# Eight row tiles of the first graph layer turned by VectorE flips and DMA moves in place of TensorE transposes

**Profiler page.** The page is one execution under the profiler, slowest core; times in us unless marked ns, Lnnn a source line. Parts: engine busy times, 40 slices in busy tenths (PEclk is TensorE's granted clock), DMA queues, the critical chain, the costliest instruction groups (busy, mean ns, idle before and its releaser), DMA issues.

```text
span 2302.6 us, 33774 instructions
## 1 busy us (share of the span) xinstructions
PE 2259.9 (98%) x12815; PEld 1152.3 (50%) x12815; DVE 1420.0 (62%) x2670; ACT 560.9 (24%) x743; POOL 161.5 (7%) x291
## 2 busy tenths in 40 slices
PE   7989999999999999999999999999999999999998
PEld 4545555545555555545554555555555554444443
DVE  5886666554666766676775566666666667433332
ACT  3873333222222122212133221222122223200000
POOL 0001111110000000000000000000000000011110
PEclk9999999999999999999999999999999999999999
DMA  9748868860344444444453044443344445234442
GB/s 367 295 172 278 302 249 290 292 200 1 105 124 126 125 118 126 116 110 118 120 168 107 30 136 125 119 126 110 111 118 118 118 114 159 92 135 141 152 143 78
DMA packets 121517, 347.16 MB, mean 151 GB/s; under 512 B 22078, under 2 KB 55870, under 8 KB 103266
## 3 DMA queue, kind: packets, MB, share of 16 engines
q1 hardware_dynamic: 107170, 298.29, 40.4%
q0 software_dynamic: 14256, 47.62, 6.2%
HBM read 209.67 MB, written 78.49 MB: 125 GB/s over the span
## 4 chain that ended last, share of the span: by engine, by line
PE 87%; DVE 4%; SPq 3%; ACT 2%; issue 2%; DMA 2%; POOL 0%; DVEq 0%; ACTq 0%; POOLq 0%
PE bank L911 46%; PE bank L826 23%; PE bank L797 8%; PE bank L811 5%; PE bank L847 2%; SPq L523 2%; PE bank L863 1%; ACT junk L971 1%; DMA arow<-in_adj 1%; DVE cmax L1413 1%; PE bank L738 1%; DVE deg L1204 1%; ACT arow L1074 0%; PE bank L908 0%; DMA pT<-in_adj 0%
## 5 line engine op out<-in xcount | busy, mean ns | idle before, releaser
L911 PE MATMUL bank<-v,pT 128*128 128x512 f16 x5248 | 1159.7, 379 | 1.6 <-DVE pT L1357 1.1
L911 PEld LDWEIGHTS bank<-v,pT 128*128 128x128 f16 x5248 | 511.5, 98 | 586.3 <-issue 4.3
L826 PE MATMUL bank<-xT,qT 128*128 128x512 f16 (+1 forms) x3168 | 617.4, 354 | 0.5 <-DVE qT L1390 0.5
L826 PEld LDWEIGHTS bank<-xT,qT 128*128 128x128 f16 x3168 | 293.1, 98 | 312.4 <-DVE qT L1390 1.0
L1034 ACT ACTIVATE pT<-columns 128x1408 f16<-128x1408 f32 x80 | 110.2, 1377 | 562.9 <-DMA columns<-blocks 562.9
L797 PE MATMUL bank<-w,xT 128*128 128x512 f16 x1056 | 231.7, 379 | 2.0 <-ACT v L1017 1.2
L1074 ACT ACTIVATE arow<-arow,negmax,const 128x2708 f32<-128x2708 f32 x44 | 116.3, 2643 | 372.5 <-DVE negmax L1431 197.3
L1288 DVE STREAM_TRANSPOSE blocks<-arow 128x2688 f32<-128x2688 f32 x40 | 119.1, 2978 | 120.2 <-ACT arow L1074 120.2
L797 PEld LDWEIGHTS bank<-w,xT 128*128 128x128 f16 x1056 | 102.3, 98 | 127.8 <-issue 7.8
L1413 DVE TENSOR_REDUCE cmax<-arow 128x1 f32<-128x512 f32 (+1 forms) x264 | 158.8, 615 | 2.5
L1366 DVE SCALAR_TENSOR_TENSOR pT<-bank,ascale,pT 128x512 f16<-128x512 f32 x132 | 88.0, 679 | 94.3 <-ACT pT L1056 93.6
(11 more groups left out here) (188 smaller groups left out, 1323.1 us busy)
## 6 DMA issues: line engine op xcount, KB each, us to landing
arow<-in_adj SPq DMA_DIRECT2D x67, 1354.0 KB, 6.5
columns<-blocks SPq DMA_DIRECT2D x640, 88.0 KB, 2.1
turned_adjacency<-pT SPq DMA_DIRECT2D x22, 1376.0 KB, 6.2
pT<-turned_adjacency SPq DMA_DIRECT2D x22, 1376.0 KB, 5.8
x_rows<-xn POOLq DMA_DIRECT2D x66, 256.0 KB, 2.4
x_turned<-xt SPq DMA_DIRECT2D x264, 64.0 KB, 4.6
xr<-x_rows POOLq DMA_DIRECT2D x66, 256.0 KB, 3.1
blocks<-x_turned SPq DMA_DIRECT2D x46, 256.0 KB, 5.4
```

Of the source, the lines that this page charges most:

```text
L826: last = nc.tensor.matmul(b[:, 0:w], qT[:, s, qh, k, :], xT[:, xh, k, 512 * c:512 * c + w], start=(n == 0), stop=(n == 3 * KD - 1))
L911: last = nc.tensor.matmul(out_bank[s][:, :], pT[:, s, ph * TILES + k, :], v16[:, k, vh, :], start=(k == 0 and ph + vh == 0), stop=(k == TI ...
```

**Starting point.**

| | before |
|---|---|
| median of 3 runs | 2302.18 us (2301.6 to 2308.3) |
| the profiled execution | 2304.24 us, its span 2302.6 us |
| TensorE matmuls busy | 2259.9 us, 98% of the span |
| VectorE busy | 1420.0 us, 62% |
| ScalarE busy | 560.9 us, 24% |
| TensorE in the chain that ended last | 87% |
| HBM traffic | 125 GB/s over the span |

**Task.**

```python
def layer0(x, adj, W, b):
    dis = (adj.sum(axis=1) + 1e-8) ** (-0.5)
    h = (dis[:, None] * adj * dis[None, :]) @ x
    return h @ W.T + b
...
x = layernorm(x + layer0(x, adj, L0_gnn_W, L0_gnn_b))
x = layernorm(x + attention(x, adj, ...))            # scores * adj
x = layernorm(x + attention(x, adj, adj, ...))       # scores + adj + adj
x = layernorm(x + relu((a_norm(adj) @ x + x) @ W + b))
```

**Patch.** Tiles 5, 7, ... 19 of layer 0 (`FLIPPED_FIRST`) are flipped and moved as the inner tiles of layers 1 and 2 are; the row before such a tile no longer has `turn_group`, and its halves are split from `columns` by `split_hi_of` and `split_lo_of`. VectorE flips tile t + 2 in row t, ahead of the low halves of tile t + 1. The requests for `adj` are reordered. As `blocks` and `columns` are now in use in layer 0, the turned x of layer 1 arrives in a ring of two slots in `qT` instead of five in `blocks`, and the split weights are put together in `w16`. The maximum and the scale of a weight matrix are taken one row later.

```diff
+FLIPPED_FIRST = tuple(range(5, TILES - 1, 2))
...
-            return X_RING // 2 if l == 1 else X_RING
+            return 2 if l == 1 else X_RING
...
+            if l == 1:
+                return qT[:, r, :, :, :].rearrange("p h k n -> p (h k n)").bitcast(F32)
...
-        unit_halves = columns_flat[:, 0:KD * D].bitcast(F16).rearrange("p (h n) -> p h n", h=2)
-        first_halves = w16[:, :, :, :].rearrange("p h k n -> p h (k n)")
+        unit_halves = w16[:, :, :, :].rearrange("p h k n -> p h (k n)")
...
@@ SyncE, per row t of layer 0
-                    if l == 0 and t < 2:
+                    if l == 0 and not last:
...
+                    ahead_free = l == 0 and t % 2 == 0 and t + 1 in FLIPPED_FIRST
...
+                        if t + 2 in FLIPPED_FIRST:
+                            move(0, t + 2, s)
+                        if ahead_free and t + 3 < TILES:
+                            load(0, t + 3, 1 - s)
                         if t >= 2:
                             fetch_turned(1, t - 2)
+                        if t + 2 in FLIPPED_FIRST:
+                            load(0, t + 3, 1 - s)
                         if not first:
                             store_turned(0, t - 1, 1 - s)
-                        if not is_tail(t) and not first:
+                        if t + 2 in FLIPPED_FIRST:
                             keep(t + 1, 1 - s)
+                        elif not is_tail(t) and not first:
+                            keep(t + 1, 1 - s)
+                            if t + 3 < TILES and not ahead_free:
+                                load(0, t + 3, 1 - s)
...
@@ TensorE, aggregate
                         if l == 0:
-                            if not is_tail(t):
+                            if not is_tail(t) and t + 1 not in FLIPPED_FIRST:
                                 turn_group(t + 1, 1 - s, g)
-                            pe.wait_ge(group_lo, CHUNKS * t + g + 1)
+                            if t not in FLIPPED_FIRST:
+                                pe.wait_ge(group_lo, nth_group(0, t, g) + 1)
...
@@ ScalarE, rows
-                    if l == 0 and not is_tail(t):
+                    if l == 0 and t + 1 in FLIPPED_FIRST:
+                        split_hi_of(t + 1, 1 - s)
+                        if t % 3 == 0 and t <= 3 * UNITS:
+                            unit_hi(t // 3 - 1)
+                    elif l == 0 and not is_tail(t):
                         copy_tail(t + 1, 1 - s)
                         for g in range(CHUNKS):
                             hi_of_group(t + 1, 1 - s, g)
...
@@ VectorE, rows
                     for g in range(CHUNKS):
-                        if l == 0 and not is_tail(t):
+                        if l == 0 and t + 2 in FLIPPED_FIRST and g == (0 if t in FLIPPED_FIRST else 2):
+                            flip(0, t + 2, s)
+                        if l == 0 and t + 1 in FLIPPED_FIRST:
+                            if g in (0, 2):
+                                split_lo_of(t + 1, 1 - s, (g // 2,))
+                        elif l == 0 and not is_tail(t):
                             lo_of_group(t + 1, 1 - s, g)
                         if not first:
+                            if g == 0 and l == 0 and t % 3 == 0 and 0 < t <= 3 * UNITS:
+                                unit_scale(t // 3 - 1)
                             if g == 1:
                                 update(t - 1, 1 - s)
+                            if g == 1 and l == 0 and t % 3 == 2 and t < 3 * UNITS:
+                                unit_largest(t // 3)
```

More of the change, by code:

```diff
@@ L285, in group_bank @@
         def group_bank(l, t, s, g):
-            return turn_bank[(nth_group(l, t, g) if l == 0 and isinstance(t, int) and t < 2 else s * CHUNKS + g) % 4]
+            return turn_bank[(nth_group(0, t, g) if l == 0 else s * CHUNKS + g) % 4]
         w_in = {i: sem(f"w_in{i}") for i in (WK1, WQ2, WK2, WV2, W0, WQ1)}
@@ L395, in graph_layers, with inner_before, turned_before @@
         INNER = TILES - 2
+        FLIPS = len(FLIPPED_FIRST)
+        def inner_before(l):
+            return FLIPS + (l - 1) * INNER
         def inner(l, t):
-            return (l - 1) * INNER + t - 1
+            return FLIPPED_FIRST.index(t) if l == 0 else inner_before(l) + t - 1
+        def turned_before(t):
+            return len([i for i in range(t) if i not in FLIPPED_FIRST])
         def ends_before(l, t):
-            return TILES * min(l, 1) + 2 * max(l - 1, 0) + (t if l == 0 else t // (TILES - 1))
+            return turned_before(t) if l == 0 else turned_before(TILES) + 2 * (l - 1) + t // (TILES - 1)
         PAIR = [(0, 0), (0, 1), (0, 2), (1, 0), (0, 3), (1, 1), (0, 4), (1, 2), (0, 5), (1, 3), (1, 4), (1, 5)]
@@ L502, in load @@
                     else:
-                        sp.wait_ge(flipped, (l - 1) * INNER)
-                elif l == 0 or isinstance(t, int) and t == 2:
+                        sp.wait_ge(flipped, inner_before(l))
+                elif l == 0 and t - 2 not in FLIPPED_FIRST or isinstance(t, int) and t == 2:
                     sp.wait_ge(group_turned, groups_of(l, t - 2))
@@ L542, in fetch_turned @@
                     for h in range(2):
-                        sp.wait_ge((moved if t < X_RING // 2 else half_lo)[h], (l - 1) * INNER * (MOVED if t < X_RING // 2 else 1))
+                        sp.wait_ge((moved if t < X_RING // 2 else half_lo)[h], inner_before(l) * (MOVED if t < X_RING // 2 else 1))
                 sp.dma_start(x_arrival_slot(l, t), xt_dram[l - 1, t]).then_inc(x_back[t % x_ring(l)], 16)
             def keep(t, s):
-                sp.wait_ge(group_lo, groups_of(0, t))
+                if t in FLIPPED_FIRST:
+                    for h in range(2):
+                        sp.wait_ge(half_lo[h], inner(0, t) + 1)
+                else:
+                    sp.wait_ge(group_lo, groups_of(0, t))
                 if not isinstance(t, int):
@@ L695, in body @@
                             load_x(l, t + 1, 1 - s)
-                    if l == 0 and t % 3 == 1 and t < 3 * UNITS:
+                    if l == 0 and t % 3 == 2 and t < 3 * UNITS:
                         which = UNIT_ORDER[t // 3]
@@ L788, in project @@
                             if l == 1:
-                                pe.wait_ge(group_lo, CHUNKS * TILES)
+                                pe.wait_ge(group_lo, CHUNKS * ends_before(1, 0))
                             else:
@@ L879, in aggregate @@
                         pe.wait_ge(v_lo, (l + 1) * TILES)
-                    if is_attention[l] and not is_end(t):
+                    if is_attention[l] and not is_end(t) or l == 0 and t in FLIPPED_FIRST:
                         for h in range(2):
@@ L990, in _ @@
                     act.wait_ge(scales_set, 1)
-                    nc.scalar.activation(first_halves[:, 0, :], slot(W0T), ACT.Copy, scale=early_scale[:, 0:1]).then_inc(split_hi, 1)
+                    nc.scalar.activation(unit_halves[:, 0, :], slot(W0T), ACT.Copy, scale=early_scale[:, 0:1]).then_inc(split_hi, 1)
                 elif o < 3:
@@ L1031, in split_hi_of @@
                         act.wait_ge(kept[1], 16 * TILES // 2)
+                    if l == 0:
+                        act.wait_ge(kept[s], per_slot(0, t, s) - 16)
                     for h in range(2):
                         act.wait_ge(moved[h], (inner(l, t) + 1) * MOVED)
-                        nc.scalar.activation(half_of_pT(s, h), columns[:, 2 * h:2 * h + 2, :, :], ACT.Copy, scale=2.0 ** P_BITS)\
+                        nc.scalar.activation(half_of_pT(s, h), columns[:, 2 * h:2 * h + 2, :, :], ACT.Copy,
+                                             scale=2.0 ** P_BITS if l else ascale[:, 0:1])\
                             .then_inc(half_hi[h], 1)
@@ L1112, in rows @@
                             hi_of_group(t + 1, 1 - s, g)
+                            if g == 2 and t % 3 == 0 and t <= 3 * UNITS:
+                                unit_hi(t // 3 - 1)
                     if l == 0 and t >= X_LAG:
                         x_hi(t - X_LAG, 1)
-                    if l == 0 and t % 3 == 2 and t < 3 * UNITS:
-                        unit_hi(t // 3)
                 if l == 0:
@@ L1225, in _ @@
             dve.wait_ge(split_hi, 1)
-            nc.vector.scalar_tensor_tensor(first_halves[:, 1, :], slot(W0T), early_scale[:, 0:1], first_halves[:, 0, :],
+            nc.vector.scalar_tensor_tensor(unit_halves[:, 1, :], slot(W0T), early_scale[:, 0:1], unit_halves[:, 0, :],
                                            ALU.mult, ALU.subtract).then_inc(split_lo, 1)
@@ L1283, in flip @@
                 n = inner(l, t)
-                dve.wait_ge(exps_done, (l - 1) * TILES + t + 1)
+                if l:
+                    dve.wait_ge(exps_done, (l - 1) * TILES + t + 1)
+                else:
+                    dve.wait_ge(a_in[s], a_loaded(0, t, s))
                 for h in range(2):
@@ L1347, in split_lo_of @@
                 def split_lo_of(t, s, halves_=(0, 1), l=l):
```

(6 more changed lines are left out.)

**Forecast.** TensorE was taken to bound layer 0, with DMA close to its limit: 2302.2 us, less 15 us kept from the removed transposes, plus 2 us at the first flip, gives 2289 us, between 2282 and 2301 us 8 times in 10.

**Effect.** The edit cost 0.57% of the run time.

The changed kernel took 2317.22 us in the median of 6 runs (2313.95 to 2319.04) against 2303.67 us before (6 runs, 2301.6 to 2308.3): a ratio of 1.0057, 95% interval 1.0044 to 1.0070. It is slower by 13.5 us, where 2289 us had been forecast.

What follows compares the result with a forecast made beforehand.

Steps and rivals of the forecast that it cites:

- VectorE has room: Layer 0, two rows: with the 3.0 us flip VectorE is busy some 24 of the 30.0 us TensorE needs.
- The saving: Layer 0: 22 transposes, 2.4 us a row, leave eight rows, at most 19.2 us, all on TensorE's path.
- The DMA demand: Layer 0: with a 1.4 MB move of 3.9 to 4.9 us, two rows need 30 to 31 us of DMA.
- it fits: Layer 0, per pair of rows: VectorE's some 24 us with the flip go into TensorE's 30.0 us.
- 1.9 of 2.4 us stay per pair: Layer 0, eight pairs of rows: 1.9 of the 2.4 us saved on TensorE remain, 15 us in all.
- The 2 us at the first flip: Row 3: flip waits for `adj` requested late in row 2, holding up VectorE's low halves; about 2 us lost.
- case for a slower kernel: Layer 0: crowded queues deliver `adj` or moved halves late; 33.5 us a pair, 2311 us; slower by over 0.3%: chance 0.09.

**Why the prediction was wrong.**

The prediction said: TensorE bounds layer 0, its transposes leave eight rows, 2.4 us each; VectorE has room; the DMA engines need 30 to 31 us per pair of rows against TensorE's 30.0; so 15 us are won, 2 us are lost at the first flip, and the time is 2289 us. Measured were 2317.2 us, 13.5 us slower than before.

**The saving was right.** The 176 transposes are gone, and a pair of rows with nothing in its way took 30.0 us instead of 32.4, so 19.2 us were there to be had.

**The DMA demand was about right, and its sum was not what counted.** The DMA engines were busy 0.86 of the stretch of the eight pairs, 0.86 x 273.5 / 8 = 29.4 us a pair. With the moves cut to a fifth of their bytes, but still 16 requests each, the kernel took 2312.1 us, only 5.1 us less. While SyncE made the requests of the first move the share was 0.45, and 20 us later it was 0.98: the work was bunched by the order and time of the requests. What counted was which bytes stood ahead of a tile that was waited for.

**The step that failed is the one from "it fits" to "1.9 of 2.4 us stay per pair".** It compared sums of busy time and left out the chain that a flipped tile runs through within three rows (13.8 + 16.2 + 13.8 = 43.8 us): request of `adj`, flip, 16 requests of the move, split. Three things on it were not priced.
- The requests themselves. SyncE needs 10.0 to 13.1 us for the 16 of a move, and the next `adj` tile stands behind them in program order. With six requests in place of 16 the kernel took 2303.9 us, 13.3 us less than with the whole change; 16 requests with still fewer bytes took 2312.1 us. So some 8 of the 13.3 us are the requests, and the rest goes with the bytes.
- The weight matrices, the largest part. In every third row up to 2 MB of them were requested, in rows 4, 10 and 16 in front of `adj` of a flipped tile and in rows 7 and 13 in front of a move. With these transfers small the kernel took 2299.9 us, 17.3 us less than the whole change: the longest wait for `adj` fell from 14.2 to 9.2 us, and VectorE's waits for the high halves of moved tiles from 19.9 to 4.6 us. Before the change the same transfers did no harm, as nothing on VectorE waited for `adj` or for a move in this layer. Requesting them behind `adj` instead won 3.6 us, no more than the noise (the two 95% intervals overlap), since VectorE then waited 20.1 us for the weights in place of 16.6 us for `adj`.
- VectorE's program order. From row 5 on the flip stands at the head of a row, in front of the low halves for which TensorE waits. VectorE stood 38.2 us in front of flips, once for 14.2 us, and TensorE then waited 5.8 us; VectorE's mean load, 0.68 of the stretch, hid that. The sum of 38.2 us is not the cost: with the weight transfers small it was still 35.2 us, in shorter waits. No run moved the flip within the row.

**The 2 us at the first flip were too few, and came another way.** The flip waited 2.7 us for its tile, but TensorE didn't wait for VectorE there: it waited 3.5 us for the next `adj` tile, requested behind the 16 requests of the move. With only tiles 17 and 19 flipped the four rows around them lost 7.0 us against the ideal, and with small weight transfers the first three pairs of rows still lost 12 us; with six requests a move in addition 4.6 us were left.

**The outcome, stated outright:** of 19.2 us saved on TensorE, 33.4 us were given back: 26.2 us as TensorE's waits, 20.7 of them for a VectorE that had mostly waited for late `adj` tiles or moved halves, and most of the rest as slower matmuls after them. The main cause is the order and time of requests in the one SyncE queue: the weight matrices ahead of tiles and moves (17.3 us when made small) and the 16 requests a move with their bytes (13.3 us when cut to six). With both edits the kernel took 2289.8 us, 27.4 us less than with the whole change. The other parts of the change cost nothing: without any flipped tile the kernel took 2303.6 us.

The prediction's case for a slower kernel had the mechanism in part, crowded queues that deliver late and a SyncE queue held in order by its waits, at 33.5 us a pair and 2311 us; measured were 34.2 us a pair. It lacked the time of the requests themselves. It was given too small a chance. What stays open is how much of the weight transfers' cost is their bytes in front of `adj` and how much VectorE's fixed place for their maximum: no run moved that place. Nor was it tried to ask for a move with fewer, larger requests of the same bytes.

**What to carry to other kernels.**

When work leaves the engine that bounds a kernel, follow one item through the new chain in time: when can its first request go out, what stands ahead of it in the same queue, how long are the requests themselves, and what else waits behind the engine that takes it up. Busy shares that add up to a fit don't answer that. An engine that runs in program order and waits for a transfer at the head of a row delays everything after it in that row, so a wait moved to another in-order engine is still a wait. With half of a move's requests put on ScalarE's queue, ScalarE stood 16.4 us until the first flip was done, and the kernel took 2321.2 us. The sum of such waits is no measure of the loss either; what counts is whether one outlasts the work that the bounding engine still has.

**What the runs showed of the hardware.**

A request on SyncE took about 0.59 us for a transfer of 88 KB within SBUF between 32 partitions (0.51 to 1.74 us over the 128 of them from 200 to 480 us), and shrinking it to 16 KB left the median of one at 0.59 us and the 16 at 10.0 us or more. For these moves the time went by the request, not by its bytes. A request for an `adj` tile of 1354 KB took 0.46 us in the median. With a landing time of 2.2 us in the median the transfers of a move were thus spread out by their requests.

When SyncE and ScalarE made eight of the 16 requests each, side by side, the first move took their queues 5.0 and 5.4 us. Row 3 to row 19 took 273.8 us all the same, and the transfers landed 3.5 and 3.7 us after their requests in the median instead of 2.2. The Trainium skill's page "DMA: Bandwidth & Descriptors", section "Issuing engines are not separate DMA queues", says that requests from several engines only save the time to initiate them, which is "usually small relative to the DMA itself". The first half agrees with the 10.1 us that became 5.0 us. These moves are not such a usual case: 0.59 us of request stand against a transfer that lands after 2.2 us, and 16 of them fill most of a row of 13.8 us.
